# Keys and values of a cross attention's first head group projected at the end of the self attention before it

**Profiler page.** One profiled execution on the slowest core, in us unless ns is written; L12 is line 12 of the kernel. 1 busy time (PEld: TensorE's weight loads), 2 busy tenths in 40 slices (PEclk: granted clock), 3 DMA queues, 4 the chain that ended last, 5 costly groups with the idle time before them and its releaser, 6 DMA issues. The chain is left out here.

```text
span 1613.3 us, 29442 instructions
## 1 busy us (share of the span) xinstructions
PE 1546.1 (96%) x10964; PEld 1292.5 (80%) x10964; DVE 945.1 (59%) x1708; ACT 796.6 (49%) x2404; POOL 752.7 (47%) x615
## 2 busy tenths in 40 slices
PE   8999999999998999989999889999999999999997
PEld 5887988888876678777777678888888888888875
DVE  3968303333376888677766745555555555555656
ACT  3353325444443555437988645444455444554432
POOL 1303225444342898744433556555454555554413
PEclk9999999999999999999999999999999999999998
DMA  5010200010321354004001021010110110100001
GB/s 190 1 40 2 59 21 22 21 42 2 106 80 41 104 183 154 30 2 124 2 2 54 27 95 48 30 53 19 48 40 27 40 37 30 34 27 14 1 1 52
DMA packets 62258, 76.81 MB, mean 48 GB/s; under 512 B 12265, under 2 KB 41445, under 8 KB 62118
## 3 DMA queue, kind: packets, MB, share of 16 engines
q1 hardware_dynamic: 61798, 74.64, 14.6%
q0 software_dynamic: 320, 0.29, 0.2%
HBM read 72.82 MB, written 2.10 MB: 46 GB/s over the span
## 5 line engine op out<-in xcount | busy, mean ns | idle before, releaser
L1380 POOL TENSOR_TENSOR xa_rs<-xa_ms,minus_half 128x5 f32<-128x5 f32 x64 | 74.6, 1166 | 149.9 <-DVE xa_ms L1660 149.8
L1387 POOL TENSOR_TENSOR xa_prob<-xa_prob,xa_inv 128x512 f32<-128x512 f32 x64 | 66.6, 1040 | 139.8 <-DVE xa_inv L1627 139.8
L957 POOL TENSOR_TENSOR xa_prob<-xa_prob,xa_inv 128x1024 f32<-128x1024 f32 x32 | 61.3, 1917 | 139.8 <-DVE xa_inv L1249 139.8
L1655 DVE TENSOR_REDUCE xa_ssq<-pre 128x4 f32<-128x512 f32 x64 | 43.9, 686 | 131.9 <-ACT pre L1587 131.9
L1601 ACT ACTIVATE xa_prob<-xa_prob,xa_peak 128x128 f32<-128x128 f32 x256 | 99.8, 391 | 41.9 <-DVE xa_peak L1671 41.9
L109 PE MATMUL late_bank<-late_q_hi,xT_hi 128*128 128x512 f32 x284 | 117.7, 414 | 0.0
L1228 DVE TENSOR_REDUCE xa_peak<-xa_score 128x4 f32<-128x1024 f32 x32 | 39.1, 1223 | 132.8 <-PE xa_score L1046 132.8
L2005 DVE SCALAR_TENSOR_TENSOR ff_acc<-ff_ring,ff_sT,ff_acc 128x512 f32<-128x512 f32 x140 | 100.2, 747 | 24.9 <-ACT ff_acc L1958 16.0
L111 PE MATMUL late_bank<-late_q_lo,xT_hi 128*128 128x512 f32 x284 | 112.4, 396 | 0.0
L110 PE MATMUL late_bank<-late_q_hi,xT_lo 128*128 128x512 f32 x284 | 112.3, 395 | 0.0
L1587 ACT ACTIVATE pre<-late_bank 128x512 f32<-128x512 f32 x64 | 38.2, 597 | 140.4 <-PE late_bank L111 140.4
(11 more groups left out here) (461 smaller groups left out, 4992.3 us busy)
## 6 DMA issues: line engine op xcount, KB each, us to landing
pre<-in_wq SPq DMA_DIRECT2D x8, 1024.0 KB, 5.5
late_raw_o<-in_wo SPq DMA_DIRECT2D x8, 1024.0 KB, 5.3
pre<-in_wq SPq DMA_DIRECT2D x16, 192.0 KB, 3.4
pre<-in_wo SPq DMA_DIRECT2D x16, 192.0 KB, 3.9
ff_dn_q<-in_down_w SPq DMA_DIRECT2D x5, 512.0 KB, 3.8
ff_dn_z<-in_down_z SPq DMA_DIRECT2D x5, 512.0 KB, 5.5
ff_dn_s<-in_down_s SPq DMA_DIRECT2D x5, 512.0 KB, 6.6
pre<-in_xT SPq DMA_DIRECT2D x8, 256.0 KB, 5.9
```

Of the source, the lines that this page charges most:

```text
L957: pool.tensor_tensor(prob[:, t % 3, :, :], prob[:, t % 3, :, :], bc(inv[:, t % 3, :], 2, [P, Q, KEYS]), ALU.mult).then_inc(s["norm"], 1)
L1380: pool.tensor_tensor(rs[:, :], ms[:, :], m.minus_half[:, 0:Q + 1], ALU.pow).then_inc(s["rs"], 1)
L1387: pool.tensor_tensor(prob[:, u % 2, :, :], prob[:, u % 2, :, :], bc(inv[:, u % 2, :], 2, [P, Q, S]), ALU.mult).then_inc(s["norm"], 1)
L1655: dve.tensor_reduce(ssq[:, 0:Q], qn[:, :, :], AX, ALU.add).then_inc(s["ssq"], 1)
```

**Timings so far.**

- median of 3 runs: 1613.07 us (1612.07 to 1614.41)
- profiled execution: 1615.1 us, its span 1613.3 us
- mean granted TensorE clock: 0.986
- PE busy: 1546.1 us, 96%
- DVE busy: 945.1 us, 59%
- ACT busy: 796.6 us, 49%
- POOL busy: 752.7 us, 47%

**Task.**

```python
# x: (8, 128, 512), ctx_4096: (8, 128, 512) after reshape, all float32
x = _layernorm(x + _L1_attn_ref(x, w_qkv, b_qkv, w_out, b_out))      # 32 heads of 16, ALiBi, causal

def _L1_xattn_ref(hidden_states, cross_attention_states, attention_mask, Wq, Wk, Wv, Wo, q_norm_w, k_norm_w):
    H, KVH, HD = (32, 8, 128)
    q = (hidden_states @ Wq.T)...            # 32 query heads
    k = (cross_attention_states @ Wk.T)...   # 8 key heads, each for 4 query heads
    v = (cross_attention_states @ Wv.T)...
    q, k = _rmsnorm(q, q_norm_w), _rmsnorm(k, k_norm_w)
    probs = softmax(q @ k.T / sqrt(HD) + attention_mask)
    return (probs @ v).reshape(bsz, q_len, H * HD) @ Wo.T
x = _layernorm(x + _L1_xattn_ref(x, ctx_4096, ...))
```

**Change tried.** In the self attention's last steps POOL alone splits the context, in eight pieces of half a row of chunks; DVE splits the first head group's key and value weights; TensorE projects keys and values of the eight batch elements (`keys_of`), four among the last steps, in place of three runs of idle products, and four behind the last output rows; ACT copies them from PSUM to a buffer (`keep`). The buffer `m.kept` holds half of the ALiBi table before that, and its place becomes `late_q_hi1` after it. In the cross attention the first eight units read the buffer, so TensorE's first eight projections of keys and values and their splits are gone. POOL's query splits for group 1, which overwrite the buffer, wait for its readers, and the last of them moves behind the roots of step 7. The turn of batch element 6 for the norm moves behind the last output rows.

```diff
-        self.q_hi, self.q_lo = (sb("late_" + n, [P, 2, KC, D], F32R) for n in ("q_hi", "q_lo"))
+        q_hi1 = sb("late_q_hi1", [P, KC, D], F32R)
+        self.q_hi = (sb("late_q_hi0", [P, KC, D], F32R), q_hi1)
+        self.q_lo = sb("late_q_lo", [P, 2, KC, D], F32R)
...
+def first_keys(m, b):
+
+    return m.kept[:, b // 2, b % 2 * 2 * P:(b % 2 + 1) * 2 * P]
...
+        def keys(u):
+
+            return kvp[:, 0:KW] if u >= B else first_keys(m, u)
...
                 for g in range(G + 1):
-                    if g == 1:
-                        sp.wait_ge(s["kv0_lo"], 2)
-                    elif g:
+                    if g > 1:
                         sp.wait_ge(s["split_kv"], PIECES_KV * (g - 1))
...
                 def split_q(g, i):
                     if i == 0:
                         pool.wait_ge(s["ld_q"], 16 * g)
                         pool.wait_ge(s["q_mm"], B * (g - 1))
+                    if g == 1:
+                        pool.wait_ge(s["v_lo"], 2 * i + 2)
+                        pool.wait_ge(s["kn"], 2 * i + 2)
...
-                    if 4 <= t < B:
+                    if 4 <= t < B - 1:
                         split_q(1, b - 4)
                         split_o(1, b - 4)
...
                     if 2 <= t < UNITS:
                         roots(t)
+                    if t == B - 1:
+                        split_q(1, b - 4)
+                        split_o(1, b - 4)
...
                 for t in range(UNITS):
-                    project_kv(t)
+                    if t >= B:
+                        project_kv(t)
...
                 for i in range(2):
-                    act.activation(kv_hi[:, 0, 2 * i:2 * i + 2, :], raw_kv[:, 2 * i:2 * i + 2, :], ACT.Copy).then_inc(s["kv0_hi"], 1)
-                for i in range(2):
-                    act.activation(q_hi[:, 0, 2 * i:2 * i + 2, :], raw_q[:, 2 * i:2 * i + 2, :], ACT.Copy).then_inc(s["q0_hi"], 1)
+                    act.activation(q_hi[0][:, 2 * i:2 * i + 2, :], raw_q[:, 2 * i:2 * i + 2, :], ACT.Copy).then_inc(s["q0_hi"], 1)
...
-                        act.activation(kn[:, :], kvp[:, 0:HD], ACT.Square, accum_out=ssq[:, Q:Q + 1]).then_inc(s["ksq"], 1)
+                        act.activation(kn[:, :], keys(t)[:, 0:HD], ACT.Square, accum_out=ssq[:, Q:Q + 1]).then_inc(s["ksq"], 1)
...
-                        dve.tensor_scalar(kn[:, :], kvp[:, 0:HD], rs[:, Q:Q + 1], None, ALU.mult).then_inc(s["kn"], 1)
+                        dve.tensor_tensor(kn[:, :], keys(t)[:, 0:HD], rs[:, Q:Q + 1].to_broadcast([P, HD]), ALU.mult).then_inc(s["kn"], 1)
...
+    QK_END = max(QK_AT) + 1
+    CTX_AT = {QK_END + n: (n,) for n in range(6)} | {UNITS - 1: (6, 7)}
...
+        kw_hi, kw_lo = (wv_hi[:, 2 * n:2 * n + 2, :].rearrange("p c (a n) -> p (c a) n", a=2) for n in range(2))
...
-        alibi = sb("alibi", [P, AC, HC, S])
+        halves = (m.kept, sb("alibi", [P, KC, D]))
+        alibi = [h[:, 2 * c:2 * c + 2, :].rearrange("p a (b n) -> p (a b) n", n=S) for h in halves for c in range(2)]
...
             def _(pool):
-                    if UNITS - 4 <= t < UNITS:
-                        k = t - (UNITS - 4)
-                        pool.wait_ge(s["c_hi"], k + 1)
-                        pool.tensor_tensor(m.cT_lo[:, k, :], raw_c[:, k, :], raw(m.cT_hi[:, k, :]), ALU.subtract).then_inc(s["c_lo"], 1)
+                    for n in CTX_AT.get(t, ()):
+                        if n == 0:
+                            pool.wait_ge(s["proj"], 2 + len(QK_AT) + earlier(V_AT, QK_END))
+                        if n % KC == 0:
+                            pool.wait_ge(s[f"ld_c{n // KC}"], 16)
+                        k, cols = slice(n // 2, n // 2 + 1), slice(n % 2 * HALF, (n % 2 + 1) * HALF)
+                        pool.tensor_tensor(m.cT_hi[:, k, cols], raw_c[:, k, cols], bc(m.ones[:, 0:1], 2, [P, 1, HALF]), ALU.mult).then_inc(s["c_hi"], 1)
+                        pool.wait_ge(s["c_hi"], n + 1)
+                        pool.tensor_tensor(m.cT_lo[:, k, cols], raw_c[:, k, cols], raw(m.cT_hi[:, k, cols]), ALU.subtract).then_inc(s["c_lo"], 1)
...
             def _(pe):
+                def keys_of(b):
+                    if b == 0:
+                        pe.wait_ge(s["masked"], UNITS)
+                        pe.wait_ge(s["c_lo"], 2 * KC)
+                        pe.wait_ge(s["kw_lo"], 1)
+                    if b >= 4:
+                        pe.wait_ge(s["kw_out"], b - 3)
+                    for k in range(KC):
+                        last = three(pe, score4[:, b % 4, 0:PAIR], m.cT_hi[:, k, b * P:(b + 1) * P], m.cT_lo[:, k, b * P:(b + 1) * P],
+                                     kw_hi[:, k, :], kw_lo[:, k, :], k == 0, k == KC - 1)
+                    last.then_inc(s["kw_mm"], 1)
...
-                    if t in (29, 30, 32, 33, 34):
+                    if t == 33:
+                        keys_of(0)
+                        keys_of(1)
+                    if t == 34:
+                        keys_of(2)
+                    if t == 35:
+                        keys_of(3)
+                    if t in (29, 30):
                         pe.wait_ge(s["prT"], min(t - 2, UNITS))
                         idle_products(pe, m, turn[:, 0:P], 5)
...
-                    if t - 3 in NORM_AT:
+                    if t - 3 in NORM_AT and t < STEPS - 3:
                         pe.wait_ge(s["oT_lo"], min(t - 2, UNITS))
                         batch_turn(pe, m, n3, ROWS_AT[t - 3], pv[:, :])
+                batch_turn(pe, m, n3, B - 2, pv[:, :])
+                for b in range(4, B):
+                    keys_of(b)
...
             def _(act):
+                def keep(b):
+                    act.wait_ge(s["kw_mm"], b + 1)
+                    act.activation(first_keys(m, b), score4[:, b % 4, 0:PAIR], ACT.Copy).then_inc(s["kw_out"], 1)
...
+                keep(3)
+                batch_high(act, m, n3, B - 2, pv[:, :])
+                for b in range(4, B):
+                    keep(b)
...
             def _(dve):
+                    if t == UNITS:
+                        inverse(t - 1)
...
+                    if t == UNITS - 2:
+                        dve.wait_ge(s["ld_next"], 32)
+                        dve.tensor_tensor(kw_hi, first_kv(m), bc(m.ones[:, 0:1], 2, [P, KC, PAIR]), ALU.mult).then_inc(s["kw_hi"], 1)
+                    if t == UNITS - 1:
+                        dve.wait_ge(s["kw_hi"], 1)
+                        dve.tensor_tensor(kw_lo, first_kv(m), raw(kw_hi), ALU.subtract).then_inc(s["kw_lo"], 1)
...
-                    if UNITS - 4 <= t < UNITS:
-                        k = t - (UNITS - 4)
-                        dve.wait_ge(s["ld_c"], 32)
-                        dve.tensor_copy(m.cT_hi[:, k, :], raw_c[:, k, :]).then_inc(s["c_hi"], 1)
-                dve.wait_ge(s["c_lo"], KC)
+                batch_low(dve, m, n3, B - 2, pv[:, :])
...
+            if n == SHARED - 1:
+                m.kept = hold.enter_context(nc.sbuf_tensor("kept", [P, KC, D], FP32))
             if n == SHARED:
+                hold.close()
```

More of the change, by code:

```diff
@@ L1296, in cross1_stage @@
         s = {n: sem("xa1_" + n) for n in (
-            "ld_q", "ld_kv", "ld_o", "ld_c", "kv0_hi", "q0_hi", "kv0_lo", "q0_lo", "hi", "split_q", "split_kv", "split_o",
+            "ld_q", "ld_kv", "ld_o", "ld_c", "q0_hi", "q0_lo", "hi", "split_q", "split_kv", "split_o",
             "nw", "kv_mm", "q_mm", "ksq", "v", "v_lo", "sq", "ssq", "ms", "rs", "qn", "kn", "qk_turn", "kT", "qT", "score", "masked",
@@ L1355, in split_kv @@
                         pool.wait_ge(s["ld_kv"], 32 * g)
-                        pool.wait_ge(s["kv_mm"], B * (g - 1))
+                        if g > 2:
+                            pool.wait_ge(s["kv_mm"], B * (g - 2))
                     c = slice(2 * i, 2 * i + 2)
@@ L1364, in split_q @@
                         pool.wait_ge(s["q_mm"], B * (g - 1))
+                    if g == 1:
+                        pool.wait_ge(s["v_lo"], 2 * i + 2)
+                        pool.wait_ge(s["kn"], 2 * i + 2)
                     c = slice(i, i + 1)
-                    split(raw_q[:, c, :], q_hi[:, g % 2, c, :], q_lo[:, g % 2, c, :], s["split_q"])
+                    split(raw_q[:, c, :], q_hi[g % 2][:, c, :], q_lo[:, g % 2, c, :], s["split_q"])
                 def split_o(g, i):
@@ L1421, in project_kv @@
                         pe.wait_ge(s["split_kv"], PIECES_KV * g)
-                    if u:
+                    if u > B:
                         pe.wait_ge(s["kn"], u)
@@ L1425, in project_kv @@
                     for c in range(KC):
-                        if u == 0 and c % 2 == 0:
-                            pe.wait_ge(s["kv0_lo"], c // 2 + 1)
                         last = three(pe, kvp[:, 0:KW], m.cT_hi[:, c, cols], m.cT_lo[:, c, cols],
@@ L1442, in project_q @@
                         last = three(pe, qp[:, :], m.xT_hi[:, c, cols], m.xT_lo[:, c, cols],
-                                     q_hi[:, g % 2, c, :], q_lo[:, g % 2, c, :], c == 0, c == KC - 1)
```

(48 more changed lines are left out.)

2 lines of the change are left out of this document (1 added, 1 removed).

**Forecast.** A latency chain through the engines, nearly as long as TensorE's work, was to bound the cross attention's steps. Tail 7.0 plus step 8 3.4 minus gains 3.6 made 6.8 us, taken as 5.5 slower: 1618.5 us, range 1612.5 to 1624.

**After the run.** Change in run time: +1.0%.

The changed kernel takes 1630.47 us (median of 4 runs, 1624.54 to 1633.19) against 1612.57 us before; the ratio is 1.0101 (95% interval 1.0089 to 1.0114), 1.0% slower; the quotient of the two medians, 1.0111, lies in the same interval. The span of its profiled execution is 1627.5 us, at a mean granted clock of 0.982.

What follows compares the result with a forecast made beforehand.

Steps and rivals of the forecast that it cites:

- Little is gained in the cross attention: Cross attention, four steps: without the projection TensorE still waits for GpSimd's normalisation, gaining 0.3 of 1.5 us each, 1.2 us.
- Step 1 gains 1.4 us, the stage's beginning 1.0: Cross attention: step 1 has no such turn of probabilities and gains 1.4 us; the beginning, one split shorter, about 1.0 us.
- Steps 2 and 3 cost nothing: Cross attention: step 2 was said to wait already; the sum of gains held no loss for steps 2 and 3.
- Step 8 costs 3.4 us: Cross attention, step 8: GpSimd normalises only after two splits put behind step 7's scales, about 3.4 us, once.
- The tail grows by 7 us: Self attention's end: later rows, then a turn, four projections and an evacuation behind them lengthen the stage by about 7 us.
- The four other projections fill waits: Self attention's tail: the four projections not behind the last output rows stand in waits, and no time was added for them.
- 1.3 us off for DVE's casts that fall away: Self attention's tail: DVE loses its casts of the context, so the sum of 6.8 us was taken as 5.5 us.
- the sum's silence on the clock: Whole sum: its terms were lengths of work and waits, with no term for a lower TensorE clock.
- the term of 1 us for the tail's last rows: Self attention's tail: GpSimd's two last context pieces, 4.7 us, precede the last normalisation, so rows end about 1 us later.

**Why the prediction had the direction and a third of the size.**

The change takes eight projections of keys and values out of the first eight steps of a cross attention and makes them at the end of the self attention before it. The prediction was 1618.5 us, 5.5 us slower than before, between 1612.5 and 1624; the kernel takes 1630.47 us, 1.0% slower (ratio 1.0101, 1.0089 to 1.0114). In the traces the stretch that the change touches grew by 16.9 us. The main cause is that the work left a place that could not use the room and came to one that had little: the tail of the self attention (from its last mask to the next stage) grew by 10.35 us, and the cross attention's beginning and its steps 1 to 8, which lost 12 us of TensorE's work, did not shrink but grew by 6.7 us, 3.0 in steps 2 and 3 and 6.25 in step 8 against gains of 2.6.

- **Little is gained in the cross attention: right.** The prediction said that a chain through all engines (query projection, square, sum, mask, peak, exponentials, reciprocal, normalisation, turn) is nearly as long as a step, so that only 0.3 us of 1.5 is gained in each of four steps. They took 9.40 us in place of 9.59, 0.8 us in all. With seven of the eight projections left out of the kernel before, and nothing else changed, it took 1612.04 us (ratio 0.9992, 0.9981 to 1.0003): next to nothing was to be had from them.
- **Step 1 gains 1.4 us, the stage's beginning 1.0: nearly.** They gained 1.26 and 0.53 us.
- **Steps 2 and 3 cost nothing: wrong.** The prediction said that step 2 already waits and gave step 3 no change. They became 1.3 and 1.6 us longer. With the projections gone TensorE is idle longer in front of the turn, and the granted clock, 1.00 in both steps before, is 0.85 in each, since part of them runs at the lower of the two levels (1.2 GHz and not 2.4). With the projections' room filled by idle products of about the same length (2.1 us in step 2, 1.4 us in step 3), in a kernel that also had the old order of GpSimd's splits, the clock stayed at 1.00 and the two steps took 10.23 and 9.80 us for 11.77 and 11.35; the kernel went from a ratio of 1.0056 (1.0040 to 1.0073) to 1.0039 (1.0027 to 1.0051). The Trainium skill, "TensorE: Matmul & The Clock Gate", section "HAM oscillation — how this bites in real kernels", tells of the same kind of pattern in another kernel, waits between bursts of matmuls that let the clock fall so that each next burst starts at the lower rate. There the waits are for transfers, here for GpSimd; the traces of steps 2 and 3 agree, with 0.85 where TensorE waits and 1.00 where the wait is filled, while steps 4 to 7, with a wait of 1.00 us each, stay at 1.00.
- **Step 8 costs 3.4 us: the wait was right, the term too small.** The prediction said that GpSimd's normalisation comes only after two splits that were put behind step 7's roots and the scale of its keys. TensorE turned 3.5 us later than it would have, but the step grew by 6.25 us, since turn and query projection behind the wait ran at half the clock (5.25 us for 2.88). With the splits in their old order, in a kernel whose first eight units read another buffer, which these splits do not overwrite, the step took 9.59 us again, and the kernel 1623.59 us, 6.9 us less. With the splits late and TensorE kept busy by idle products in the wait, the clock was 1.00 and the projection took 2.88 us.
- **The tail grows by 7 us: mis-sized, 10.35 us.** The part behind the last output rows (a turn, four projections, an evacuation) was put at about 6 us (its terms add up to 6.6, and with the 1 us for the rows to 7.6, not 7) and measured 5.65. The last rows were to come about 1 us later and came 4.7 us later. Two things were left out of the sum. GpSimd's two last pieces took 5.7 us in place of 4.7, as one product of 1.04 us took 2.02 where DVE split the key weights beside it, a split of 2.92 us; GpSimd's last normalisation started 10.2 us behind the last mask in place of 7.5. And the first two projections, which wait for the last piece, stood in front of the last turn at a granted clock of 0.61 for their 4.4 us, behind a wait of 3.22 us that no idle products fill as they fill part of the waits there in the kernel before, so that the turn came 14.75 us behind the mask in place of 9.9. The Trainium skill, "SBUF — State Buffer", section "SBUF: two separate sides", says that a DVE operation with two inputs in SBUF and a GpSimd operation that reads SBUF exclude each other for a whole instruction. The trace agrees: DVE's split started at 910.11 beside GpSimd's normalisation, which ended at 911.95, and took 2.92 us where one alone took 1.2; GpSimd's next product started at 911.91 and ended at 913.93, 0.9 us behind the end of that split.
- **The four other projections fill waits: right, and they keep the clock up besides, which was not said.** With all eight left out, the last rows ended 22.58 us behind the last mask and with them 22.74, since without them TensorE waited 4.92 us and ran the last turn and most of the rows at half the clock. The tail still took 5.5 us longer than before, and the kernel 1624.37 us, ratio 1.0062. So of the tail's 10.35 us about 4.9 are the four projections behind the rows. The other 5.5 are, by the trace, the rows' later start (2.9 us) and slower run (1.4 us), and 1.2 us behind them, where a turn for the norm was moved. The start and the pace go with GpSimd's late normalisation and with the three runs of idle products that the change took out of the waits there. No run took GpSimd's pieces away or put the idle products back, so the share of each is not shown.
- **1.3 us off for DVE's casts that fall away: not found.** The last mask came 175 us behind the first one with and without the casts (174.97 and 174.90 us). DVE's last two casts took 2.39 us each, and the splits of the weights in their place 2.92 us each. What else sets the length of these steps was not tested.

The step that failed is the sum's silence on the clock: every wait of TensorE was priced as its own length, and steps 2 and 3 at nothing. By steps, the lower clock costs 3.0 us in steps 2 and 3 and 2.8 us in step 8. The second miss is the term of 1 us for the tail's last rows, which came 3.7 us later than forecast, by GpSimd's longer pieces and by two projections in front of the last turn, again mostly at half the clock. With the 1.3 us deducted for the casts and 1.0 us less gained in the stage's beginning and its steps 1 and 4 to 7, less 0.35 us behind the rows, that makes, within 0.1 us, the 11.4 us between the 5.5 us forecast and the 16.9 us of the traces. The measured growth of the medians, 17.9 us, is 1.0 us more than the stretch in the profiled executions shows; that is less than the spread of the runs (1624.54 to 1633.19).

**What to carry to other kernels.**

Before work is moved from a busy engine, ask what that engine would wait for without it: here the chain through the other engines was 9.40 us long in a step of 9.59, so a busy share of 100% said nothing of the gain from taking out 1.5 us. Price a new wait of TensorE twice, for its length and for the half clock of what may follow; work in such a wait is nearly free, and taking it out can cost time. Work moved to a stage's end is free only where it stands in a wait; what stands behind the stage's last needed result is paid for, here 4.9 us for four projections.

**What the runs showed of the hardware.**

- Idle products can shorten a step: six in each of steps 3 to 7 and nine in step 2, each a pair of matmuls of about 0.12 us, took steps 2 and 3 together from 23.1 to 20.0 us, with the clock at 1.00 for 0.85. Twice as many cost 5.8 us in the four steps 4 to 7.
- A product of two 128x128 float32 operands is two matmuls in the trace (24 for twelve, 2.84 us); a product of the kernel's split operands is one, and so is a turn of a 128x128 float32 block (eight in 1.04 us).
- DVE's split of 128x1024 elements, both inputs in SBUF, took 2.92 us while GpSimd worked in SBUF, and 1.2 us where GpSimd was idle (two in 2.36 us at the next stage's start).
